# Selectors and mask built on chip, mask steps alternated, and every engine's order replanned in a macaron transformer block

## The diff under test

The DMA of the selectors (the bf16 identity, the spreading matrices, the causal mask) goes. The mask is made by GpSimd, the bf16 identity by a ScalarE copy, the spreading matrices by a VectorE reduction of the identity and a ScalarE copy. Two ScalarE activations on one column are added, one Exp in attention and one Silu ahead of the third feed-forward run. Where two maxima are made together, the mask matmuls of the two alternate instead of following one another. The lists of all engines and the banks are planned anew; the later parts of the lists, cut here, are changed in the same way.

```diff
...
 E_WIDTH = [[HALF + P], [2 * HALF, HALF + P]]
 
 PACKS = {"first": (F32, [("wg", NE), ("rank", HT * NE)]),
-         "selectors": (BF16, [("ident_bf", P), ("sel", NPAIR * P), ("mask_bf", P)]),
...
                 col += w
-        c["sel"] = c["sel"].rearrange("p (c f) -> p c f", f=P)
 
 
 
...
         c["w_down"] = c["w_down"].rearrange("p (c f) -> p c f", f=D)
         up_parts = [sb(f"up_parts{i}", [P, NCH, 2, P], F32R) for i in range(2)]
 
-        table_in, table_out = sb("table_in", [P, 1]), sb("table_out", [P, 1])
...
         top = sb("top", [P, NF, HT, 8])
         lsh = sb("lsh", [P, NF, HT, NE])
         lex = sb("lex", [P, NF, HT, NE])
...
             def spread_weights(n, u, bank):
 
                 bank = claim(bank, "spread", n, u)
+                wait(s_sel, 1)
                 if u == 1:
                     wait(s_cwf, n + 1)
                 for i, ch in enumerate(UNITS[u]):
-                    last = mm(bank[:, i * HALF:(i + 1) * HALF], c["sel"][:, ch - 1, :], cw_t[n][:],
+                    last = mm(bank[:, i * HALF:(i + 1) * HALF], sel[:, ch - 1, :], cw_t[n][:],
                               start=True, stop=True)
...
 
                 bank = claim(bank, "mask")
-                wait(s_sel, 16)
+                wait(s_mask_bf, 2)
+                wait(s_ident_bf, 1)
                 for b in range(GH):
...
 
-            def max_mask(h, g, p, i, at):
-
-                two = bank_of["max_scores", h, g, p, i]
-                diag = 2 * P * at if h == 0 else (2 + at) * P
-                for b in range(GH):
-                    for s in range(2):
-                        rows = strip(2 * p + s)
-                        last = mm(two[:, s, diag + b * ROWS:diag + (b + 1) * ROWS], mask_t[rows, b, :],
-                                  eye_bf[rows, :], start=False, stop=True, skip_group_check=True)
-                return last
-
-            def max_masks(h, g, p, i):
-                if h == 0:
-                    max_mask(h, g, p, i, 0)
-                max_mask(h, g, p, i, 1 if h == 0 else i).then_inc(s_s[p], 1)
+            def max_masks(*whose):
+
+                for block in range(HT * GH):
+                    for h, g, p, i in whose:
+                        if h and block >= GH:
+                            continue
+                        at, b = (i, block) if h else divmod(block, GH)
+                        two = bank_of["max_scores", h, g, p, i]
+                        diag = 2 * P * at if h == 0 else (2 + at) * P
+                        for s in range(2):
+                            rows = strip(2 * p + s)
+                            last = mm(two[:, s, diag + b * ROWS:diag + (b + 1) * ROWS], mask_t[rows, b, :],
+                                      eye_bf[rows, :], start=False, stop=True, skip_group_check=True)
+                        if block == GH - 1 and h or block == HT * GH - 1:
+                            last.then_inc(s_s[p], 1)
 
             def max_scores(h, g, p, i, bank):
 
                 claim_max(h, g, p, i, bank)
                 for step in range(2):
                     max_products(h, g, p, i, step)
-                max_masks(h, g, p, i)
...
                 for step in range(2):
                     max_products(*first, step)
                     max_products(*second, step)
-                max_masks(*first)
-                max_masks(*second)
+                max_masks(first, second)
 
             def two_scores(first, second, banks):
 
...
             wait(s_warm, 1)
-            keep_warm(11, bank=0)
+            keep_warm(11, bank=5)
             wait(s_xn, 1)
-            features(0, bank=0)
-            keep_warm(1, bank=1)
-            keep_warm(1, bank=1)
-            wait(s_xf, 1)
-            logits(0, bank=1)
-            wait(s_xhi, 1)
-            gate_up(0, 0, bank=2)
-            other_up(0, 0, bank=0)
+            features(0, bank=5)
+            keep_warm(1, bank=0)
+            keep_warm(1, bank=4)
             keep_warm(1, bank=3)
             keep_warm(1, bank=3)
-            gate_up(0, 1, bank=3)
-            other_up(0, 1, bank=1)
+            wait(s_xf, 1)
+            logits(0, bank=6)
+            turned_mask(bank=7)
+            wait(s_xhi, 1)
+            gate_up(0, 0, bank=0)
+            other_up(0, 0, bank=1)
+            gate_up(0, 1, bank=5)
+            other_up(0, 1, bank=2)
             gate_up(0, 2, bank=4)
-            other_up(0, 2, bank=5)
-            gate_up(0, 3, bank=6)
-            other_up(0, 3, bank=7)
-            gate_up(0, 4, bank=2)
+            other_up(0, 2, bank=6)
+            gate_up(0, 3, bank=3)
             wait(s_cwp[0], 1)
-            weights_t(0, bank=3)
-            other_up(0, 4, bank=4)
-            spread_weights(0, 1, bank=3)
-            ffn_down(0, 0, bank=0)
-            spread_weights(0, 2, bank=1)
+            weights_t(0, bank=5)
+            other_up(0, 3, bank=0)
+            ffn_down(0, 0, bank=4)
+            spread_weights(0, 1, bank=5)
+            spread_weights(0, 2, bank=7)
+            gate_up(0, 4, bank=1)
+            other_up(0, 4, bank=3)
+            spread_weights(0, 3, bank=7)
             wait(s_xn, 2)
-            features(1, bank=6)
-            spread_weights(0, 3, bank=2)
+            features(1, bank=2)
             ffn_down(0, 1)
-            turned_mask(bank=1)
-            logits(1, bank=3)
-            spread_weights(0, 4, bank=7)
-            gate_up(1, 0, bank=4)
+            wait(s_xf, 2)
+            logits(1, bank=6)
+            spread_weights(0, 4, bank=5)
+            gate_up(1, 0, bank=0)
+            gate_up(1, 1, bank=2)
             ffn_down(0, 2)
-            gate_up(1, 1, bank=1)
-            other_up(1, 0, bank=2)
             ffn_down(0, 3)
             ffn_down(0, 4)
-            gate_up(1, 2, bank=3)
-            gate_up(1, 3, bank=4)
-            weights_t(1, bank=5)
-            other_up(1, 1, bank=0)
-            other_up(1, 2, bank=1)
-            ffn_down(1, 0, bank=5)
-            spread_weights(1, 1, bank=0)
-            spread_weights(1, 2, bank=2)
+            gate_up(1, 2, bank=5)
+            other_up(1, 0, bank=0)
+            gate_up(1, 3, bank=7)
+            other_up(1, 1, bank=3)
...
-            select(0, banks=(4, 0, 1, 2))
-            values_in(0, bank=3)
+            select(0, banks=(2, 5, 4, 7))
+            values_in(0, bank=6)
             wait(s_stack[0][0], 1)
-            two_max((0, 0, 0, 0), (0, 0, 1, 0), banks=(6, 4))
+            two_max((0, 0, 0, 0), (0, 0, 1, 0), banks=(0, 2))
+            fill(1, bank=6)
+            fill(1, bank=7)
+            wait(s_stack[0][1], 1)
...
                 chunks = slice(UNITS[u][0], UNITS[u][-1] + 1)
                 sp.dma_start(up_whole[:, chunks], t["w_up"][:, chunks]).then_inc(s_up[u], 16)
             sp.dma_start(x_all[:, tiles(1), :], x_dram[:, tiles(1), :]).then_inc(s_x[1], 16)
-            sp.dma_start(packs["selectors"][:], t["selectors"]).then_inc(s_sel, 16)
             cut = EARLY_DOWNS * D
             sp.dma_start(packs["downs"][:, 0:cut], t["downs"][:, 0:cut]).then_inc(s_downs[0], 16)
             sp.dma_start(packs["downs"][:, cut:], t["downs"][:, cut:]).then_inc(s_downs[1], 16)
...
+
+            def causal_mask():
+                nc.gpsimd.memset(mask_bf[:], 0.0).then_inc(s_mask_bf, 1)
+                pool.wait_ge(s_mask_bf, 1)
+                nc.gpsimd.affine_select(out=mask_bf[:], in_=mask_bf[:], compare_op=ALU.is_ge, fill=BIG, base=0,
+                                        pattern=[[-1, P]], channel_multiplier=1).then_inc(s_mask_bf, 1)
 
             def pad_weights():
 
 
             nc.gpsimd.memset(table_in[:], 0.0).then_inc(s_table, 1)
             nc.gpsimd.memset(minus_half[:], -0.5).then_inc(s_exponent, 1)
+            causal_mask()
+            zero_values(0)
+            zero_maxima(0)
+            ones_values(0)
+            ones_rows()
             identity()
-            pad_weights()
-            clear_selections()
-            ones_rows()
-            zero_values(0)
             inverse_root(0)
             up_low(1)
-            ones_values(0)
+            pad_weights()
             up_low(3)
             up_low(4)
             inverse_root(1)
+            weighted(0, 2)
+            clear_selections()
+            weighted(0, 4)
+            head_columns()
             fill_selections()
-            weighted(0, 2)
-            weighted(0, 4)
             route_weights(1)
-            zero_values(1)
             inverse_root(2)
-            head_columns()
             weighted(1, 1)
-            ones_values(1)
+            zero_maxima(1)
             weighted(1, 2)
...
         def _(sc):
+            def exp_table():
+                nc.scalar.activation(table_out[:, 1:2], table_in[:], ACT.Exp)
+
+            def silu_table():
+                nc.scalar.activation(table_out[:, 2:3], table_in[:], ACT.Silu)
+
...
 
+            def short_identity():
+                sc.wait_ge(s_ident, 2)
```

(179 more changed lines are left out.)

185 lines of the change are left out of this document (70 added, 115 removed).

## The program it belongs to

```python
def ffn(x):                        # x: 256 tokens at a time here, D = 128
    scores = softmax(x @ Wg.T)     # 16 experts, the best 2 kept, others 0
    cw = keep_top2(scores)
    h = silu_gated(einsum('td,edh->teh', x, W1))     # u * silu(g), H = 64
    return einsum('te,teh,ehd->td', cw, h, W2) + silu_gated(x @ Ws1) @ Ws2
def attn(x):                       # 16 heads of 8 channels, 512 tokens, causal
    q, k = xpos_rotate(split(x @ Wq.T + bq), split(x @ Wv.T + bv))
    w = softmax(causal(q @ k.T / sqrt(128)))
    return merge(w @ split(x @ Wk.T + bk)) @ Wo.T + bo
x = x + 0.5 * ffn(layernorm(x))
x = x + attn(layernorm(x))
x = x + 0.5 * ffn(layernorm(x))
```

## Where the time went without the edit

| | |
|---|---|
| time, median of 3 (range) | 105.33 us (105.28 to 107.59) |
| the profiled execution's own time | 105.02 us |
| its span, slowest core | 103.3 us (cores 102.9 to 103.3) |
| granted TensorE clock | 0.999 to 1.0 |
| TensorE matmul busy | 97.7 us (95%), 1226 matmuls |
| VectorE busy | 76.8 us (74%) |
| ScalarE busy | 65.4 us (63%) |
| GpSimd busy | 46.1 us (45%) |
| chain that ended last | TensorE 72%, VectorE 16%, GpSimd 3%, DMA 3% |

### Its profile

One profiled execution on the slowest core, in us unless ns is written; L12 is line 12 of the kernel. 1 busy time (PEld: TensorE's weight loads), 2 busy tenths in 40 slices (PEclk: granted clock), 3 DMA queues, 4 the chain that ended last, 5 costly groups with the idle time before them and its releaser, 6 DMA issues.

```text
span 103.3 us, 3122 instructions; the slowest of 8 cores (102.9 to 103.3 us)
## 1 busy us (share of the span) xinstructions
PE 97.7 (95%) x1226; PEld 79.3 (77%) x1226; DVE 76.8 (74%) x206; ACT 65.4 (63%) x125; POOL 46.1 (45%) x93
## 2 busy tenths in 40 slices
PE   5969999999999999999899999999999999999990
PEld 1347998999999867757766666665886999999990
DVE  5659899927667699999999898887805472876951
ACT  5147956993752162977676968969998922696100
POOL 7405954569796021162625634335186592400000
PEclk9999999999999999999999999999999999999999
DMA  2989998100000000000000000000000000000101
GB/s 53 146 198 294 327 276 200 48 0 0 0 10 0 0 0 6 3 0 6 0 6 0 0 6 0 6 0 3 6 0 0 0 6 0 0 0 0 51 6 51
DMA packets 2702, 4.42 MB, mean 43 GB/s; under 512 B 384, under 2 KB 1536, under 8 KB 2560
## 3 DMA queue, kind: packets, MB, share of 16 engines
q1 hardware_dynamic: 2688, 4.22, 16.0%
HBM read 3.96 MB, written 0.26 MB: 41 GB/s over the span
## 4 chain that ended last, share of the span: by engine, by line
PE 72%; DVE 16%; POOL 3%; issue 3%; DMA 3%; ACT 1%; DVEq 0%; POOLq 0%
PE ps L353 25%; PE ps L384 16%; PE ps L571 8%; DVE neg_max L1412 4%; PE ps L509 4%; PE ps L344 4%; DVE neg_max L1410 3%; DMA x_all<-in_x 3%; PE ps L460 2%; DVE neg_max L1409 2%; PE ps L395 2%; PE ps L581 2%; PE ps L323 1%; PE ps L435 1%; POOL rstd L909 1%
## 5 line engine op out<-in xcount | busy, mean ns | idle before, releaser
L353 PE MATMUL ps<-xf_parts,up_parts 128*128 128x256 f32 x216 | 30.2, 289 | 0.2 <-POOL up_parts L874 0.2
L353 PEld LDWEIGHTS ps<-xf_parts,up_parts 128*128 128x128 f32 x216 | 27.0, 189 | 0.9 <-POOL up_parts L874 0.7
L384 PE MATMUL ps<-c_downs,hid 128*128 128x128 f32 x144 | 18.0, 275 | 0.0
L1412 DVE TENSOR_REDUCE neg_max<-ps 128x2 f32<-128x768 f32 (+1 forms) x16 | 16.6, 1084 | 1.1 <-PE ps L470 1.0
L384 PEld LDWEIGHTS ps<-c_downs,hid 128*128 128x128 f32 x144 | 17.1, 192 | 0.1
L884 POOL TENSOR_TENSOR hid<-product,spread 128x512 f32<-128x512 f32 x10 | 12.7, 1279 | 8.6 <-ACT spread L1065 7.0
L1099 ACT ACTIVATE probs_b<-ps 128x1024 f32<-128x1024 f32 (+1 forms) x16 | 14.0, 921 | 2.3 <-PE ps L509 2.0
L1337 DVE TENSOR_TENSOR product<-ps,act 128x512 f32<-128x512 f32 x16 | 10.8, 686 | 3.0 <-PE ps L353 2.7
L1073 ACT ACTIVATE act<-ps 128x512 f32<-128x512 f32 (+1 forms) x20 | 10.6, 561 | 1.7 <-PE ps L353 1.7
L460 PE MATMUL ps<-stacked 32*128 32x256 f32 (+1 forms) x96 | 9.4, 317 | 0.6 <-DVE neg_max L1412 0.3
L509 PE MATMUL ps<-q_less,stacked 32*128 32x256 f32 (+1 forms) x96 | 9.5, 307 | 0.2
(11 more groups left out here) (116 smaller groups left out, 174.4 us busy)
## 6 DMA issues: line engine op xcount, KB each, us to landing
c_rows<-in_rows SPq DMA_DIRECT2D x1, 1026.0 KB, 13.3
probs_b<-in_w_up SPq DMA_DIRECT2D x4, 256.0 KB, 6.0
c_late<-in_late SPq DMA_DIRECT2D x1, 512.0 KB, 10.3
c_selectors<-in_selectors SPq DMA_DIRECT2D x1, 320.0 KB, 6.9
c_downs<-in_downs SPq DMA_DIRECT2D x1, 320.0 KB, 8.0
x_all<-in_x SPq DMA_DIRECT2D x2, 128.0 KB, 4.5
c_downs<-in_downs SPq DMA_DIRECT2D x1, 256.0 KB, 8.1
probs_b<-in_w_up SPq DMA_DIRECT2D x1, 128.0 KB, 3.6
```

Source lines behind the costliest of these rows:

```text
L353: last = mm(bank[:, i * HALF:(i + 1) * HALF], up_parts[a][:, ch, side, :], xf_parts[n][:, b, :], start=(e == 0), stop=(e == len(UP_TERMS) ...
L384: last = mm(out, hid[:, k % HID_SLOTS, j * HALF + i * P:j * HALF + (i + 1) * P], c["w_down"][:, UNITS[u][j], :], start=first, stop=(u == N ...
L1412: v.tensor_reduce(out[:, i], two[:, :, 0:(3 + i) * P], AX.X, ALU.max, negate=True).then_inc(s_max[p], 1)
```

## Timing with the edit

The kernel now needs 1.0% more time.

The changed kernel takes 106.85 us (median of 6 runs, 105.81 to 117.73) against 105.38 us (105.16 to 107.59) for the kernel before, measured beside it: a ratio of 1.0104, with a 95% interval of 1.0071 to 1.0138. It is 1% slower. Comparisons and means leave out executions in which one die ran at a lower clock, such as the one of 117.73 us, and the ratios alone also leave out those over 1.5% above the kernel's fastest.

The account below looks back on a forecast made before the run. It took TensorE to bound the kernel outside attention and VectorE to be full in mid-attention. Terms 0.34 + 0.1 - 0.1 + 0.5 + 0.2 gave about 1.0 us, from 105.3 to 104.3 us, range 102.4 to 106.0 us.

Parts of the forecast that it names:

- the sum of one core's rows: Whole kernel: gains and losses read from profile rows add to about 1.0 us, from 105.3 to 104.3 us.
- the mask out of the unbroken run: TensorE's unbroken run: mask made on chip moves ahead of 9.21 us, into a wait for weights, saving 0.34 us.
- an earlier start: Start: ScalarE's copy for the low weights comes before the high features, so TensorE's unbroken run may begin 0.1 us sooner.
- less 0.1: Start: selectors' new ScalarE copy and two VectorE reductions behind the first statistics cost 0.1 us for a late start.
- Attention (0.5 us): Attention: masks alternating over four strips and changed order close small VectorE and TensorE gaps, half the idle, 0.5 us.
- The Silu table and the last stage (0.2 us): Second feed-forward stage: the 1.28 us Silu table load comes while ScalarE waits, gaining 0.2 us at most.
- The other side: Late attention: 16 maxima delayed 0.1 us each by the new order add 1.6 us, giving 106.9 us; no separate chance.

## Looking back

### Why the prediction missed

The prediction was wrong: it said 104.3 us, with 106.0 us as the upper end, and the kernel takes 106.85 us, 1% more than before and not 1% less.

**The main cause.** The new orders make the typical core faster, but they let single cores end late and lengthen what comes after a core's last instruction; the slowest of eight cores and this tail set the time. Take 37 executions of the changed kernel and five close variants with the new orders, and 65 of the kernel before and two variants with the old. The median core went from 103.33 to 102.93 us (0.40 us less), the slowest from 103.83 to 104.57 us (0.74 more), and the part of the time outside the spans from 1.72 to 2.19 us (0.47 more): 1.2 us together. The shares differ between measurements of the same kernel. In the four executions behind the ratio of 1.0104 the slowest core averaged 103.85 us, as with the old orders, and the part outside 2.64 us; in ten later ones 0.93 us of the loss was in the slowest core and 0.27 us outside. Cores of 104.4 us or more were 28 of 296, about one in ten, with the new orders and 4 of 520 with the old. At one in ten, more than half of all executions have one, as 1 - 0.9^8 = 0.57; it was 23 of the 37.

Making the selectors on chip is not the cause: the kernel before with only that took 0.9995 times its time (0.9973 to 1.0017), with 0 of 64 cores that late. That kernel also lacks the alternating masks and the two small activations, which no run took apart from the orders.

**The step that failed most is to go from the sum of one core's rows to the time of the chip, "from 105.3 to 104.3 us".** It has no term for a core that is later than the traced one and none for what follows the last instruction. Both grew:

- A last fetch of TensorE's program behind the end. With the old orders the last block is fetched at 98.2 to 99.0 us on all 24 traced cores, beside matmuls. With the new ones, which have three matmuls fewer, the fetch starts 0.9 to 2.4 us after the last instruction on 32 of 56 traced cores (those of the kernel with the old order in the first stage alone among them). Three traced executions end with it: they took 105.81, 105.91 and 107.00 us, with no span over 103.4 us, and on one core of each the fetch landed at 106.12, 106.22 and 107.32 us, each 0.31 or 0.32 us above the time. In the kernel before the time is less than the end of the trace's records by as much: on core 1 they end at 105.33 us, for a time of 105.02 us. They landed 2.9 to 3.9 us after the end of the slowest span. In the five other traced executions with new orders no fetch landed more than 1.8 us after it, and the part outside was 1.96 to 2.07 us. With four small matmuls added at the start the last fetch was at 98.0 to 99.2 us on all cores, and the part outside 1.96 us in each of three executions. So this fetch accounts for 0.6 to 1.6 us of the three traced executions. In four untraced ones the part outside was as long (2.5 to 3.1 us), which the same would explain.
- A late final store. On 3 of 64 traced cores with the new orders and on none of 24 with the old ones, the core ended 4.1 to 4.4 us after its last VectorE operation began and not 2.3, so 1.8 to 2.1 us more. On those three, and on no other, the last fetch of TensorE's program fell between the issue of the store and its end. That the fetch is the cause is likely and not shown.
- The weights that one core gets late, told below.

The Trainium skill, page "Runtime: NRT & Kernel Launch", section "Instruction fetch mechanics", has the program arrive in blocks of 256 instructions through a DMA queue of its own, the crossing "mostly hidden". The traces agree with the block, one transfer of 0.02 MB at a time, and with "mostly", as the last one lengthened three traced executions.

In the executions without such a long tail the part outside is still 1.96 to 2.15 us with the new orders, against 1.67 to 1.77 us with the old. It is not the number of semaphores (1.72 us with three more), not the making on chip (1.72), not the first stage's order (2.05 to 3.24 with the old one), and not the place of the last fetch (1.96 with it back). The order of attention and after, the masks, and the small activations are left open.

A lower clock need not be a loss of its own. Mean granted clocks of 0.997 or less, down to 0.984, occurred only with the new orders, on 14 cores, all of them late (104.3 to 106.3 us). No trace caught one of these. But on all 71 traced cores whose fall of the clock is on record it fell from 1.0 (2.4 GHz) to 0.5 (1.2 GHz) only after the core's last matmul. A core with a late store shows it; the store is in the second stretch. After the stretch and its length come the busy times of TensorE (with its matmuls), its weight loads, VectorE, ScalarE and GpSimd, then the clock, the DMA share and GB/s:

```profile
98.00:101.60 3.60, 3.59 (x33) 3.40 (x31) 2.48 (x5) 0.00 (x0) 0.00 (x0) 1.00 0.00 0
101.60:105.40 3.80, 0.00 (x0) 0.00 (x0) 0.29 (x1) 0.00 (x0) 0.00 (x0) 1.00 0.14 39
105.40:106.00 0.60, 0.00 (x0) 0.00 (x0) 0.00 (x0) 0.00 (x0) 0.00 (x0) 0.57 0.00 0
```

As an estimate, a mean of 0.984 over 106.3 us is 2 x 0.016 x 106.3 = 3.4 us at half clock; at the end of the core that is a fall at 102.9 us, and the falls on record came at 102.7 to 106.7 us. So the low mean may be the mark of a late end and not its reason.

**Making the selectors on chip, and the mask out of the unbroken run (0.34 us and 0.1 us for an earlier start, less 0.1).** The gain was right. The sixteen mask matmuls moved to 7.75 us, ahead of the up projections, and on a core without a wait attention's first scores came 35.77 us after the start, 0.33 us sooner. What failed is that the sum has nothing for a wait for weights: its 0.1 us was for the new copy and reductions at the start. The first down projection moved from 15.1 to 15.5 us to about 13.5 us, while its weights are issued only half a microsecond sooner, at 4.6 us, and land 6.8 to 10.6 us later, by core. In the old order a landing 10.0 us after issue still cost nothing. In the new one the wait was 0.35 us on one core and 1.48 us on another, on TensorE's own chain and so carried to the end. With the competing loads held back until the weights had landed, they took 7.1 to 7.7 us and nothing waited. The Trainium skill, page "DMA: Bandwidth & Descriptors", section "Latency and other measured facts", gives the access latency of the memory as 0.2 us on average and 2 us at high load. The traces agree in direction: with other loads running the same load was up to 3 us later.

This wait alone is not the cause. With the loads held the kernel was still 1.0116 times the one before, with 0.48 us lost in the slowest core and 0.63 us outside the spans. When the first down projection was put later, another core's up weights came late (0.29 us at TensorE), and when the down weights were issued earlier, the last up weights did (1.12 us). The new order spent the slack of the whole first stage, not of one load.

**Attention (0.5 us).** It brought 0.10 us on a core without a wait: 35.81 us became 35.71. VectorE was busy for 12.83 of 12.90 us in the middle of it before and 12.87 after; the gaps of TensorE that were counted as half recoverable were its slack beside a full engine.

**The Silu table and the last stage (0.2 us).** The last stage took 0.14 us longer, 28.94 us for 28.80. The table loads moved, but TensorE had set that stage and still does (busy 28.83 of 31.11 us). So the sum of 1.0 us on one core was 0.29 us on that core.

**The other side.** The warning was of maxima that come late in attention, for 106.9 us. The number was near by chance. The mechanism did not occur: in the middle of attention VectorE, which makes the maxima, was as busy as before, and attention as a whole was 0.10 us shorter.

### What to carry to other kernels

Before an order is tightened, compare when each load is needed with the latest landing over all cores, not with the one of the core on the page: here 13.5 us against 11.4 to 15.2. A plan that is worth a few tenths of a microsecond on one core can cost more through rare late cores when the slowest of eight counts, so judge it by the slowest core of many executions and read median, slowest and the part outside the spans apart. Look also at what the core still does after its last instruction: here a few matmuls more or fewer decided whether the last block of the program was fetched beside matmuls or behind the end. And when a change is made of a part that builds something and a part that reorders, time the first alone in the old order; here that one run named the part that lost.

### What the runs showed of the hardware

- The same load of 320 KB, issued at the same point of the program, landed 6.8 to 10.6 us after its issue on different cores of a chip, and in 7.1 to 7.7 us once two later loads of 1.5 MB together were held back.
- After a wait for this load the first four matmuls took 0.68 us, where without it they took 0.61 us, in the kernel before and with the loads held, at a granted clock of 1.000 over the span.
- A final store of 64 KB that as a rule keeps the sequencer waiting 1.2 us kept it 3.0 to 3.3 us on 3 cores, each time with a fetch of 16 KB of TensorE's program beside it.
- The time outside the spans differs by program: 1.7 us in all kernels with the old orders, 2.0 to 2.15 us in those with the new, and up to 3.6 us where a fetch of 16 KB of TensorE's program lands after the last instruction. Such a fetch took 0.9 to 1.7 us, and three traced executions ended 0.3 us before its landing, both counted from the core's first instruction.
